# Quarters of the array for conv3 and for the rank-8 down-projection y1

**Trace summary.** The page is one execution under the profiler, slowest core; times in us unless marked ns, Lnnn a source line. Parts: engine busy times, 40 slices in busy tenths (PEclk is TensorE's granted clock), DMA queues, the critical chain, the costliest instruction groups (busy, mean ns, idle before and its releaser), DMA issues.

```text
span 88.7 us, 1355 instructions
## 1 busy us (share of the span) xinstructions
PE 82.8 (93%) x454; PEld 63.0 (71%) x454; DVE 65.6 (74%) x152; ACT 49.4 (56%) x95; POOL 34.6 (39%) x51
## 2 busy tenths in 40 slices
PE   6989999999999999999999999999998999998920
PEld 2322857687487788889898999998965978565710
DVE  5977993894695974999386758886599997687730
ACT  4253250895266399996894949810026554571850
POOL 6902346598207005902969542900032015020400
PEclk9999999999999999999999999999999999999999
DMA  2899000000000000000000000000000000000075
GB/s 51 304 398 381 18 0 0 0 0 0 0 4 7 0 0 0 0 0 0 7 4 0 0 0 0 0 0 7 0 0 0 0 0 0 0 4 0 0 257 216
DMA packets 2278, 3.68 MB, mean 41 GB/s; under 512 B 224, under 2 KB 1632, under 8 KB 2272
## 3 DMA queue, kind: packets, MB, share of 16 engines
q1 hardware_dynamic: 1984, 3.18, 9.8%
q10 hardware_dynamic: 288, 0.42, 1.5%
HBM read 2.55 MB, written 1.05 MB: 41 GB/s over the span
## 4 chain that ended last, share of the span: by engine, by line
PE 78%; DVE 7%; DMA 5%; ACT 4%; issue 2%; DVEq 0%; ACTq 0%
PE ps L1125 13%; PE ps L1206 10%; PE ps L1092 9%; PE ps L1107 8%; PE ps L950 6%; DMA pa<-in_pack_a 5%; PE ps L1084 4%; PE ps L993 3%; PE ps L994 3%; PE ps L999 3%; PE ps L983 2%; PE ps L939 2%; PE ps L1041 2%; DVE bn_st L809 2%; PE ps L972 2%
## 5 line engine op out<-in xcount | busy, mean ns | idle before, releaser
L760 DVE TENSOR_REDUCE nmx<-ps 128x1 f32<-128x1024 f32 x8 | 9.8, 1222 | 5.3 <-PE ps L1092 5.2
L543 ACT CAST et_h<-ps 128x512 fp32r<-128x512 f32 x16 | 8.6, 589 | 3.5 <-PE ps L1107 2.9
L644 DVE TENSOR_TENSOR et_l<-ps,et_h 128x512 fp32r<-128x512 f32 x16 | 10.2, 681 | 0.4 <-ACT et_h L543 0.4
L537 ACT ACTIVATE ex<-ps,nmx 128x1024 f32<-128x1024 f32 x8 | 9.1, 1132 | 0.0
L1107 PE MATMUL ps<-ident,ex 128*128 128x128 f32 x64 | 8.4, 274 | 0.0
L931 PE MATMUL ps<-const-bfloat16-1.0 128*128 128x512 bf16 x22 | 7.4, 479 | 0.8 <-PEq L1315 0.8
L1107 PEld LDWEIGHTS ps<-ident,ex 128*128 128x128 f32 x64 | 7.3, 140 | 1.0 <-issue 0.2
L428 POOL TENSOR_TENSOR v<-x_sb,z 128x512 f32<-128x512 f32 x4 | 5.2, 1302 | 5.1 <-ACT x_sb L549 5.0
L1084 PE MATMUL ps<-p_h,t_h 128*128 128x512 f32 x16 | 6.6, 414 | 0.0
L1092 PE MATMUL ps<-p_h,t_l 128*128 128x512 f32 x16 | 6.4, 400 | 0.0
L1092 PE MATMUL ps<-p_l,t_h 128*128 128x512 f32 x16 | 6.3, 395 | 0.0
(11 more groups left out here) (216 smaller groups left out, 203.2 us busy)
## 6 DMA issues: line engine op xcount, KB each, us to landing
x_sb<-in_x SPq DMA_DIRECT2D x2, 512.0 KB, 4.5
out<-z SPq DMA_DIRECT2D x4, 128.0 KB, 2.0
w2t_sb<-in_w2t SPq DMA_DIRECT2D x1, 384.0 KB, 5.5
w3t_sb<-in_w3t SPq DMA_DIRECT2D x1, 384.0 KB, 5.8
wz_in_sb<-in_wz3t SPq DMA_DIRECT2D x1, 256.0 KB, 6.0
out<-z SPq DMA_DIRECT2D x1, 256.0 KB, 2.6
out<-z ACTq DMA_DIRECT2D x1, 256.0 KB, 2.8
pb<-in_pack_b SPq DMA_DIRECT2D x1, 164.0 KB, 4.9
```

The lines of the kernel that those rows point to most:

```text
L537: nc.scalar.activation(ex[:, i % 2, :], pair(SCORE[i]), ACT.Exp, bias=nmx[:, i:i + 1], accum_out=rsum[:, i:i + 1]).then_inc(ex_done, 1)
L543: nc.scalar.copy(et_h[:, b * HT:(b + 1) * HT, ms(i)], bank(TRANS + b).rearrange("p (j n) -> p j n", j=HT)).then_inc(eth_ready, 1)
L644: return nc.vector.tensor_tensor(dst, src, as32(high), ALU.subtract)
L760: nc.vector.tensor_reduce(nmx[:, i:i + 1], pair(SCORE[i]), axis=AX.X, op=ALU.max, negate=True).then_inc(mx_done, 1)
```

**Starting point.**

| | before |
|---|---|
| median of three runs (lowest to highest) | 90.69 us (90.64 to 90.80) |
| the profiled execution, its own time | 90.49 us |
| its span in the trace | 88.7 us |
| TensorE busy | 82.8 us (93%) |
| VectorE busy | 65.6 us (74%) |
| ScalarE busy | 49.4 us (56%) |
| GpSimd busy | 34.6 us (39%) |
| granted TensorE clock | 1.0 |

**Reference program.**

```python
# layer 0: masked grouped convolutions, G = 4
out = relu(gconv(x * m1, w1, 0))        # 256 -> 64 channels
out = relu(gconv(out * m2, w2, 1)) * m2 # 64 -> 64, 3x3
z   = relu(gconv(out, w3, 0) + x)       # conv3: 64 -> 256, 1x1, 4 groups
# layer 1: normalised over everything, rank 8
xn = (z - mean(z)) * rsqrt(var(z) + EPS)
y  = einsum('bchw,mc->bmhw', xn, W_down)        # W_down is 8 x 256
x  = z + 0.3 * einsum('bmhw,mc->bchw', y, W_down)
# layer 2: attention with t, p, g = Wt x, Wp x, Wg x; layer 3: t, p, g again, and a group norm
```

**Change tried.** Conv3 runs over the halves of the columns outside and the channel tiles inside, and each product takes only the 32 rows that its channel tile draws on (a quarter of the array's rows in place of a half). Y1's products of channel tiles 0 and 1 aren't summed in PSUM any more: each takes 32 columns of the array (a quarter in place of a half) and leaves its sum in its own quarter of the partitions. `y1s` now holds the high parts of both partial sums in one half of the partitions and their low parts in the other, and the contraction of the rank-8 products adds them. The bias goes into one of the two partial sums alone: `wsum` is set to zero and reduced on quarters 0 and 2 only. The memset of `y1s` on GpSimd is dropped.

```diff
-        N_CONST = 5 + ORDER + 1
+        N_CONST = 4 + ORDER + 1
...
-            nc.gpsimd.memset(as32(y1s[:, :, :]), 0.0).then_inc(const_ready, 1)
...
-            act.wait_ge(y1_done, 2)
+            act.wait_ge(y1_done, 2 * KT)
...
+            nc.vector.memset(wsum[:, :], 0.0).then_inc(wsum_ready, 1)
...
-            nc.vector.reduce_sum(wsum[:, :], wd, axis=AX.X).then_inc(wsum_ready, 1)
+            dve.wait_ge(wsum_ready, 1)
+            for h in range(2):
+                q = quad(2 * h)
+                nc.vector.reduce_sum(wsum[q, :], wd[q, :], axis=AX.X).then_inc(wsum_ready, 1)
...
-            dve.wait_ge(wsum_ready, 1)
+            dve.wait_ge(wsum_ready, 3)
...
             for h in range(2):
                 dve.wait_ge(y1h_ready, h + 1)
-                q = quad(2 * h + 1)
-                low(y1s[q, h, :], y1[q, :], y1s[q, h, :]).then_inc(y1s_ready, 1)
+                low(y1s[rows(1 - h), h, :], y1[rows(h), :], y1s[rows(h), h, :]).then_inc(y1s_ready, 1)
...
-            for m in range(KT):
-                for c in range(2):
-                    pe.wait_ge(c2_done, c + 1)
+            for c in range(2):
+                pe.wait_ge(c2_done, c + 1)
+                for m in range(KT):
                     for h in range(2):
-                        i = mm(ps[:, CONV3 + h * KT + m, qs(c)], w3bd[rows(h), ms(m)], c2[rows(h), qs(c)],
-                               start=(c == 0 and (m, h) != (0, 0)), stop=True, skip_group_check=True)
+                        q = quad(2 * h + m)
+                        i = mm(ps[:, CONV3 + h * KT + m, qs(c)], w3bd[q, ms(m)], c2[q, qs(c)],
+                               start=(c == 0 and (m, h) != (0, 0)), stop=True, tile_position=(q.start, 0), skip_group_check=True)
                         if c == 1:
                             i.then_inc(conv3_done, 1)
...
-            for k in range(KT):
-                for h in range(2):
-                    i = mm(ps[rows(h), Y1_BANK, :], wdt4[:, k, 0:MID], z[:, k, hs(h)], start=(k == 0), stop=(k == KT - 1))
-                    if k == KT - 1:
-                        i.then_inc(y1_done, 1)
+            for h in range(2):
+                for k in range(KT):
+                    q = quad(2 * h + k)
+                    mm(ps[q, Y1_BANK, :], wdt4[:, k, 0:QUAD], z[:, k, hs(h)], start=True, stop=True,
+                       tile_position=(0, q.start)).then_inc(y1_done, 1)
```

**Outcome.** Run time went up by 1.2%.

The changed kernel takes 91.94 us (median of 4 runs, 91.61 to 92.10) against 90.71 us before (median of 4): slower, ratio 1.0119 with a 95% interval of 1.0098 to 1.0141. The profiled execution took 91.81 us with a span of 89.7 us.

The account below looks back on a forecast made before the run. The prediction took TensorE to bound the kernel up to the first rank-8 product. Of 0.9 us saved at each of conv3 and y1, 1.1 to 1.3 us would reach that product and last: 89.55 us, between 89.1 and 90.1.

Parts of the forecast that it names:

- VectorE's extra reduction fits into an idle stretch before c2.: On VectorE ahead of conv3's input c2: the added reduction fits into idle time, so it costs the kernel nothing.
- Four quarters overlap: TensorE's conv3 and y1 products: four run at once instead of two, 0.9 us saved at each, 1.8 us in all.
- The statistics hold the gain back: At the averaging products after conv3: they wait for ScalarE's square, so about 0.55 of the first 0.9 us is kept.
- y1_b is ready 0.6 us earlier: Bias y1_b at about 23.0 instead of 23.6 us, first low part near 25.7; first rank-8 product gains 1.1 to 1.3 us.
- Behind the first rank-8 product the shift lasts.: From the first rank-8 product to the second layer's end: TensorE carries the chain, so the gain should last.
- The low parts over twice the partitions cost the same.: Low parts of y1: twice the partitions but no more elements each, so the same cost.
- The way to a slower kernel: Conv3 and y1 quarters don't overlap at all: 3 us more, 93.7 us; slower by over 0.2% was given 0.05.

**Why the prediction was wrong.**

The main cause of the slowdown is a collision of two engines that the change does not mean to touch. The change splits one small VectorE reduction (the bias sum `wsum`) in two. The instruction behind it, a scaling of 128 x 256 f32 values, is thereby pushed 0.55 us later, onto a GpSimd subtraction of 128 x 768 values that takes 1.83 us, and stands until that is over: 1.80 us instead of 0.38. VectorE's next work is conv3's input, so TensorE stood for 1.1 us. With the scaling put ahead of the two reductions the changed kernel took 90.42 us instead of 91.94, and with GpSimd's subtraction made to start after the scaling 90.47 us; the kernel before with nothing but the split reduction took 92.26 us. The kernel before took 90.72 us beside them.

Point by point:

- *"VectorE's extra reduction fits into an idle stretch before c2."* This is the step that failed, and it turned the gain into a loss. The reduction's own duration, 0.41 us, does fit into the idle 0.70 us. The step priced the instruction added and put what it displaces at nothing: the scaling met GpSimd's subtraction, which in the kernel before began at 13.00 us, exactly where the scaling ended. Both were on the two engines' timelines of the kernel before.
- *Four quarters overlap: conv3 in 1.0 to 1.1 us, y1 in 1.0 us, 0.9 us saved at each.* Held nearly: conv3 took 1.15 us (2.00 before on the same timeline) and y1 1.06 us (1.94 before). This agrees with the Trainium skill, "TensorEngine Tiling (Array Packing)", section "Key Properties", by which different tiles of the array can load weights and multiply at the same time.
- *The statistics hold the gain back; of conv3's saving 0.55 us is kept.* The mechanism is right, the size was not. The averaging products did wait for ScalarE's square, but it came no earlier relative to conv3's start: 6.24 us after it before (20.76 - 14.52) and 6.23 us after (22.25 - 16.02). The products began 6.58 us after conv3's start in place of 6.79 (21.31 - 14.52, 22.60 - 16.02), which is 0.2 us. The forecast had let the statistics come 0.1 to 0.2 us earlier. It had also measured the room from the products' place in the chain of waits, 21.48 us, to the end of the square, 20.96 us, where the timeline has the products at 21.31 us; they start 0.15 us after the end of the square.
- *y1_b is ready 0.6 us earlier, so y1's low part ends near 25.7 us and the first rank-8 product gains 1.1 to 1.3 us.* This is the second step that failed, by size. Counted from conv3's start, y1_b and the low part behind it came 0.14 us earlier, since they hang on the statistics and on a series of VectorE steps without a pause, and not on y1's products. With them 0.47 us of slack was used up: the product began 0.60 us after the end of the first low part before, and 0.13 us after it in the changed kernel. Together that is 0.61 us (12.41 to 11.80 us). TensorE then waited 0.2 us for the low part, as forecast in kind. So even without the collision the forecast of 89.55 us was too low: the changed kernel without it took 90.42 and 90.47 us, 0.3 us under the kernel before, and outside the forecast's range of 89.1 to 90.1.
- *Behind the first rank-8 product the shift lasts.* Held: from its start to the end of the span it is 61.8 us before (88.7 - 26.93), 61.9 us in the changed kernel (89.7 - 27.82) and 61.8 us with the scaling put first (88.4 - 26.57).
- *The low parts over twice the partitions cost the same.* Held: two instructions over 64 partitions of 512 values took 1.41 us, against 1.40 us for two over 32.
- *The way to a slower kernel: the quarters don't overlap.* Not what happened; the slowdown came without any loss on TensorE's products. No row of y1 shows the 0.43 us that the forecast took for each of y1's eight instructions; they took 1.87 us with about two in flight, and twice that is 3.7 us.

What stays open is where the rest of the time goes. By the rows the collision puts conv3 1.1 to 1.2 us later, less the transfer of the packed input, while the medians with and without it lie 1.5 us apart (91.94 against 90.42 and 90.47). Part of this can be the transfer itself, which took 4.20 to 4.51 us over the profiles and is not known for the other executions. The clock does not settle it: three of the four executions of the changed kernel show a mean granted clock of 0.992 to 0.997, and two of them are its longest (92.06 and 92.10 us). But 10 of the 21 executions of the kernel before show 0.992 to 0.996 as well, with a median of 90.96 us against 90.60 us for its others. That TensorE's new idle stretch lowers the clock is thus not shown, and the profiled executions with the collision have 1.0.

Also open is why so little of the 0.61 us is left in the kernel's time. The spans did shorten: their median is 88.9 us for the kernel before and 88.4 us for both kernels without the collision. But the device time is longer than the span by 1.8 us in the kernel before and in the one with conv3 alone on quarters, and by 2.1 us in the changed kernel, 2.0 us with its scaling put first and 2.1 us with GpSimd made to wait. With nothing but the split reduction it is 2.0 us. These 0.2 to 0.3 us lie outside what the traces show.

**What to carry to other kernels.**

An instruction added to an idle stretch is priced by what it displaces: go through the instructions behind it, one by one, and look at which GpSimd instruction is in flight at their new start. Where a VectorE scaling and a long GpSimd instruction lie close together, order them by a wait or put the scaling well ahead, before moving anything in front of it. And where several engines carry a stage in turn, shortening TensorE's part is worth only its slack to the others: here 1.7 us of shorter products gave 0.6 us at the end of the stage, about 0.5 us in the span and 0.3 us in the kernel's time.

**What the runs showed of the hardware.**

The scaling (`tensor_scalar`, f32, one input and the output in SBUF, 128 x 256) stood beside GpSimd, or alone, in six traces:

| kernel | scaling, start to end | GpSimd instruction in flight ends | scaling took |
|---|---|---|---|
| before | 12.62 to 13.00 | 12.86 | 0.38 us |
| changed | 13.49 to 15.29 | 15.15 | 1.80 us |
| changed, scaling first | 12.45 to 13.16 | 13.01 | 0.71 us |
| changed, GpSimd waits | 13.21 to 13.50 | none | 0.29 us |
| before, reduction split | 13.38 to 15.17 | 15.02 | 1.79 us |
| before, conv3 on quarters | 12.80 to 13.18 | 13.03 | 0.38 us |

Alone it takes 0.29 us; otherwise it ends 0.14 to 0.15 us after GpSimd's instruction, however long that has to run. Even the 0.38 us of the kernel before were such a case, a harmless one. The reductions (0.39 to 0.41 us) and a `tensor_scalar` of 128 x 1 (0.15 us at 14.14 us, in the kernel with the scaling first) ran beside the subtraction at their usual length. The Trainium skill, "SBUF — State Buffer", section "Who interferes with whom", has this as an exclusive lock on a port pair that VectorE shares with GpSimd: `tensor_scalar` can take it, `tensor_reduce` on this chip never does, and whoever starts second blocks until the first is finished. The trace agrees on both instructions: 1.80 us for the scaling in place of 0.29, and no lengthening of the reductions. The runs show the blocking; that a port is behind it they can't show.

Two reductions over 32 partitions take 0.84 us together, where one over 128 takes 0.41: a split by partitions saves nothing per instruction.
